# GpSimd adds the output bias of the first and last attention phase, and makes the arriving norm of the last

## The edit

`add_bias` is new: GpSimd adds the bias, now held in all 128 partitions, to a tile of tokens in place, after the tile's norm has been read and before VectorE adds the result, which waits for it on a new semaphore. The products with the top row are gone from `final` in both phases. In the last phase `norm` moves from VectorE's program to GpSimd's; the first norm comes behind the first two tiles' deviations and further gathers there.

```diff
--- before.py
+++ after.py
@@ -1280,6 +1280,13 @@
     return isinstance(j, int) and j in which
 
 
+def add_bias(core, pool, i, bias):
+
+    done, at = core.attention_signals.done, core.attention_signals.at()
+    pool.wait_ge(done["normed"], at["normed"] + i + 1)
+    core.nc.gpsimd.tensor_tensor(core.x[:, i, :], core.x[:, i, :], bias, ALU.add).then_inc(done["biased"], 1)
+
+
 def add_to_x(core, link, j, result, stats):
 
     V = core.nc.vector
@@ -1295,7 +1302,7 @@
     "ACT": ("emptied", "xt_ready", "exped", "pt_ready", "ot_ready", "qt_ready", "null_ready"),
     "DVE": ("v_ready", "den_ready", "inv_ready", "lowest", "normed", "proj_read", "shifted", "p_scaled", "o_ready", "updated",
             "cleared", "soft_step", "o_step", "add_step", "k_ready", "y_stats", "y_step"),
-    "Pool": ("pool_var", "y_rstd"),
+    "Pool": ("pool_var", "y_rstd", "biased"),
 }
 
 
@@ -1496,7 +1503,6 @@
                 if i < dispatch.FIRST_LATE:
                     dispatch.window_pe(pe, i)
                 mmul(y_ps[:, 0:D], xt[:, i % XT_BUFS0, :], io["w_o"][:, 0, :], start=True, stop=False)
-                mmul(y_ps[:, 0:D], core.top_row[:, :], io["b_o"], start=False, stop=False)
                 mmul(y_ps[:, 0:D], ot[:, :], io["w_o"][:, 1, :], start=False, stop=True).then_inc(done["final"], 1)
 
             for s, v in loaded:
@@ -1575,6 +1581,11 @@
             for j in range(-4, TILES + 1):
                 if tile(j + 6):
                     tokens.rstd_out(pool, j + 6)
+                if j == -3:
+                    for s, v in loaded:
+                        pool.wait_ge(s, v)
+                if tile(j + 3):
+                    add_bias(core, pool, j + 3, io["b_o"])
                 if j == NE + 4:
                     pool.wait_ge(core.slots_cleared, NE * 16)
                 if tile(j - 1):
@@ -1629,6 +1640,7 @@
                 dve.wait_ge(done["final"], at["final"] + i + 1)
                 if i < dispatch.FIRST_LATE:
                     dispatch.window_dve(dve, i)
+                dve.wait_ge(done["biased"], at["biased"] + i + 1)
                 add_to_x(core, Link(dve, done["add_step"], at["add_step"] + i * ADD_STEPS), i, y_ps[:, 0:D], stats)
                 if i < dispatch.FIRST_LATE:
                     dispatch.behind_window_dve(dve, i)
@@ -1674,7 +1686,7 @@
     one = TILES
     core.attention_signals.phase_ends({
         **{name: one for name in ("projected", "scored", "p_turned", "pv_done", "final", "xt_ready", "pt_ready",
-                                  "ot_ready", "normed", "proj_read", "o_ready", "updated", "o_step")},
+                                  "ot_ready", "normed", "proj_read", "o_ready", "updated", "o_step", "biased")},
         "x_turned": one + 5, "lowest": 2 * one, "exped": BANKS0 * one, "cleared": 3, "add_step": one * ADD_STEPS}, 0)
 
 
@@ -2684,8 +2696,8 @@
                 pe.wait_ge(done["add_step"], at["add_step"] + ADD_STEPS * (i - 1) + 1)
                 if i < dispatch.FIRST_LATE:
                     dispatch.window_pe(pe, i)
-                mmul(y_ps[:, 0:D], ot[:, :], io["w_proj"], start=True, stop=False)
-                mmul(y_ps[:, 0:D], core.top_row[:, :], io["b_proj"], start=False, stop=True).then_inc(done["final"], 1)
+                mmul(y_ps[:, 0:D], ot[:, :], io["w_proj"], start=True, stop=True)\
+                    .then_inc(done["final"], 1)
 
             for s, v in loaded:
                 pe.wait_ge(s, v)
@@ -2773,17 +2785,32 @@
         @block.gpsimd
         def _(pool):
             updated = done["updated"], at["updated"]
+
+            def norm(i):
+                pool.wait_ge(done["x_turned"], at["x_turned"] + i - 3)
+                arrivals.rstd_here(pool, i)
+                nc.gpsimd.tensor_scalar(xn[:, i % SLOTS, :], core.x[:, i, :], core.mean_var[:, i, 0:1],
+                                        core.rstd[:, i:i + 1], ALU.subtract, ALU.mult).then_inc(done["normed"], 1)
+
             for i in range(Y_BUFS):
                 arrivals.gather(pool, i)
             for i in range(AHEAD3 - 4):
                 arrivals.rstd_out(pool, i)
                 arrivals.gather(pool, i + Y_BUFS)
+            norm(0)
             pool.wait_ge(core.slots_cleared, (NE + LAST_CLEAR) * 16)
             for j in range(-4, TILES + 1):
+                if tile(j + 5):
+                    norm(j + 5)
                 if tile(j + AHEAD3):
                     arrivals.rstd_out(pool, j + AHEAD3)
                 if tile(j + AHEAD3 + Y_BUFS):
                     arrivals.gather(pool, j + AHEAD3 + Y_BUFS)
+                if j == -3:
+                    for s, v in loaded:
+                        pool.wait_ge(s, v)
+                if tile(j + 3):
+                    add_bias(core, pool, j + 3, io["b_proj"])
                 if tile(j - 1):
                     dispatch.step_pool(pool, j - 1, updated, 2)
             dispatch.last_rows(pool, updated)
@@ -2792,12 +2819,6 @@
         @block.vector
         def _(dve):
             V = nc.vector
-
-            def norm(i):
-                dve.wait_ge(done["x_turned"], at["x_turned"] + i - 3)
-                arrivals.rstd_here(dve, i)
-                V.tensor_scalar(xn[:, i % SLOTS, :], core.x[:, i, :], core.mean_var[:, i, 0:1], core.rstd[:, i:i + 1],
-                                ALU.subtract, ALU.mult).then_inc(done["normed"], 1)
 
             def soften(i):
                 dve.wait_ge(done["scored"], at["scored"] + i + 1)
@@ -2856,12 +2878,9 @@
                 dve.wait_ge(s, v)
             for i in range(AHEAD3 - 4):
                 arrivals.arrive(dve, i)
-            norm(0)
             for j in range(-4, TILES + 2):
                 if tile(j - 2):
                     update(j - 2)
-                if tile(j + 5):
-                    norm(j + 5)
                 if tile(j + AHEAD3):
                     arrivals.arrive(dve, j + AHEAD3)
                 if tile(j + 1):
@@ -3043,8 +3062,7 @@
     out["l0a_b_q"] = column(a["L0_xattn_b_tgt"])
     out["l0a_b_k"] = column(a["L0_xattn_b_src"][:D])
     out["l0a_b_v"] = column(a["L0_xattn_b_src"][D:])
-    out["l0a_b_o"] = np.zeros((P, D), np.float32)
-    out["l0a_b_o"][0] = a["L0_xattn_b_out"]
+    out["l0a_b_o"] = everywhere(a["L0_xattn_b_out"])
     out["l0a_heads"] = c(np.tile(np.repeat(np.eye(BANK_HEADS0, dtype=np.float32), HD0, axis=0), (BANKS0, 1)))
 
     w_kv = a["L1_xattn_Wkv"]
@@ -3075,8 +3093,7 @@
     w_qkv = a["L3_xattn_w_qkv"].T
     out["l3a_w_qkv"] = c(np.concatenate([w_qkv[:, :D][:, by_bank], w_qkv[:, D:2 * D][:, by_bank], w_qkv[:, 2 * D:]], 1))
     out["l3a_w_proj"] = c(a["L3_xattn_w_proj"].T)
-    out["l3a_b_proj"] = np.zeros((P, D), np.float32)
-    out["l3a_b_proj"][0] = a["L3_xattn_b_proj"]
+    out["l3a_b_proj"] = everywhere(a["L3_xattn_b_proj"])
     out["l3a_heads"] = c(np.tile(np.eye(BANK_HEADS, dtype=np.float32), (P // BANK_HEADS, 1)))
     out["l3a_ctx_k"] = c(out["ctx_t"][by_bank, :, 0, :].reshape(P, TILES, 2, S))
     out["l3a_ctx_v"] = np.ones((B, S, H3, HD3 + 1), np.float32)
```

## What the kernel has to compute

```python
# first (L0): keys and values from ctx_2048, 8 heads
cat_tgt = jnp.concatenate([tgt, tgt_update], axis=2)     # tgt = layernorm(x)
return jnp.einsum('btf,of->bto', cat_tgt, W_out) + b_out
...
# last (L3): self attention and given keys, 16 heads
out = jnp.einsum('bhnm,bhmd->bhnd', attn, v)
out = out.transpose(0, 2, 1, 3).reshape(B, N, C)
return out @ w_proj.T + b_proj
...
x = x + _L0_xattn_ref(ctx_2048, _layernorm(x, axis=-1), ...)
x = x + _L3_xattn_ref(_layernorm(x, axis=-1), ctx_2048, ...)
```

## Baseline

| | before |
|---|---|
| median of 3 runs | 1648.13 us (1647.55 to 1650.47) |
| the profiled execution | 1644.55 us, its span 1642.8 us |
| TensorE (PE) busy | 1352.8 us, 82% |
| VectorE (DVE) busy | 1070.1 us, 65% |
| ScalarE (ACT) busy | 763.1 us, 46% |
| GpSimd (POOL) busy | 634.7 us, 39% |

### One profiled run, no edit

The page is one execution under the profiler, slowest core; times in us unless marked ns, Lnnn a source line. Parts: engine busy times, 40 slices in busy tenths (PEclk is TensorE's granted clock), DMA queues, the critical chain, the costliest instruction groups (busy, mean ns, idle before and its releaser), DMA issues. The chain is left out here.

```text
span 1642.8 us, 47975 instructions
## 1 busy us (share of the span) xinstructions
PE 1352.8 (82%) x16850; PEld 1134.1 (69%) x16850; DVE 1070.1 (65%) x3213; ACT 763.1 (46%) x2095; POOL 634.7 (39%) x861
## 2 busy tenths in 40 slices
PE   5999499699999999999499992451896599999766
PEld 4887389577877778777369952450896377777566
DVE  4888553266667667766457656762555599998554
ACT  2555255344444443444036525440443488888433
POOL 2465500412323443422430057576001645644526
PEclk9999789899999999999799995675899699999778
DMA  9950111253444310000013317211232221211142
GB/s 340 383 163 16 33 55 49 58 217 151 175 176 162 150 51 16 31 15 5 24 56 103 94 44 205 69 52 50 75 94 73 56 81 37 59 41 41 45 122 72
DMA packets 122328, 153.49 MB, mean 93 GB/s; under 512 B 24415, under 2 KB 106338, under 8 KB 116592
## 3 DMA queue, kind: packets, MB, share of 16 engines
q1 hardware_dynamic: 106480, 121.77, 22.1%
q0 software_dynamic: 13024, 27.46, 5.4%
q10 hardware_dynamic: 2592, 1.20, 0.3%
HBM read 68.28 MB, written 82.53 MB: 92 GB/s over the span
## 5 line engine op out<-in xcount | busy, mean ns | idle before, releaser
L252 POOL DMA_INDIRECT slots<-carried,dest x160 | 157.4, 984 | 62.5 <-issue 44.5
L1833 PEld LDWEIGHTS l1a_t_ps<-l1a_ctx,s_l1a_w_k 128*128 128x128 f32 x1024 | 118.2, 194 | 25.1 <-issue 25.1
L1833 PE MATMUL l1a_t_ps<-l1a_ctx,s_l1a_w_k 128*128 128x128 f32 x1024 | 124.2, 280 | 0.0
L1823 PE MATMUL l1a_vo_ps<-s_l1a_w_v,l1a_ctx 128*64 128x512 f32 x512 | 116.9, 598 | 0.0
L517 POOL DMA_INDIRECT l3a_y_back<-answers,back x64 | 64.3, 1004 | 135.6 <-DMA answers<-y_sb 119.6
L1932 ACT ACTIVATE l1a_kt<-l1a_t_ps,s_l1a_null_k 128x512 f32<-128x512 f32 x64 | 44.1, 688 | 129.1 <-PE l1a_t_ps L1833 129.1
L2732 ACT ACTIVATE l3a_probs<-l3a_s_ps,l3a_least 128x128 f32<-128x128 f32 x384 | 102.6, 407 | 2.0 <-DVE l3a_least L2806 1.9
L242 POOL TENSOR_SCALAR carried<-carried,mean_var,rstd 128x128 f32<-128x128 f32 x96 | 84.5, 888 | 5.2
L2624 PEld LDWEIGHTS l3a_t_ps<-ident,l3a_probs 128*128 128x128 f32 x512 | 59.6, 147 | 36.3 <-issue 21.8
L2725 ACT ACTIVATE l3a_pt<-l3a_t_ps 128x512 f32<-128x512 f32 x128 | 71.2, 609 | 26.0 <-PE l3a_t_ps L2624 25.2
L2806 DVE TENSOR_REDUCE l3a_least<-l3a_s_ps 128x8 f32<-128x1024 f32 x64 | 74.7, 1209 | 9.8 <-PE l3a_s_ps L2637 9.7
(11 more groups left out here) (465 smaller groups left out, 3801.2 us busy)
## 6 DMA issues: line engine op xcount, KB each, us to landing
last_slots<-l1a_zeros SPq DMA_DIRECT2D x33, 1064.0 KB, 6.9
slots<-l0a_zeros SPq DMA_DIRECT2D x8, 2112.0 KB, 13.0
xs<-slots SPq DMA_DIRECT2D x181, 64.0 KB
answers<-y_sb SPq DMA_DIRECT2D x43, 256.0 KB, 2.3
xs<-last_slots SPq DMA_DIRECT2D x39, 133.0 KB
l0a_ctx<-in_ctx_t SPq DMA_DIRECT2D x32, 128.0 KB, 7.3
l1a_ctx<-in_ctx_t SPq DMA_DIRECT2D x32, 128.0 KB
l2d_ctx<-in_ctx_tok SPq DMA_DIRECT2D x8, 512.0 KB, 6.5
```

The source lines that it names most:

```text
L252: core.nc.gpsimd.indirect_dma_start(core.table[:, :], bass.IndirectOffsetOnAxis(ap=core.dest[:, k, i:i + 1], axis=0), self.sent_rows[:, i, ...
L1823: mm = mmul(vo_ps[h * S:(h + 1) * S, b, :, :], ctx_sb[:, i % SLOTS, half, b * S:(b + 1) * S], io["w_v"][:, half, h * 512:(h + 1) * 512], s ...
L1833: mm = mmul(bank_of("keys", i, half)[:, c * P:(c + 1) * P], io["w_k"][:, part, col:col + P], ctx_sb[:, i % SLOTS, part, :], start=(part == ...
```

## On the chip

The edit hardly moved the run time (+0.25%).

The changed kernel takes 1650.86 us (median of 20 runs, 1642.85 to 1659.17); the kernel before, run beside it, 1646.17 us (20 runs, 1642.86 to 1650.47). The ratio is 1.0025, 95% interval 1.0013 to 1.0037: slower by a quarter of a per cent, some 4 us.

The account below looks back on a forecast made before the run. It took TensorE and VectorE as nearly full in both loops, GpSimd as pacing the last phase's start. First phase -1 to +2 us, last phase's 7 us gain against its losses: net about zero, 1647 us; range 1635 to 1658.

Parts of the forecast that it names:

- the balance: Whole kernel: gains and losses of both phases cancel, net about zero, 1647 us; within 0.2% given 0.27.
- the first phase's net: First attention phase: up to 7 us gained from TensorE, 3 us lost in each of two scatter bursts; net -1 to +2 us.
- GpSimd as the limit of both loops: Rival, both phases: in-order GpSimd costs every tile with scatters or gathers a microsecond or two; 1660 us; any slower end 0.35.
- The start of the last phase: Last phase's start, where GpSimd sets the pace: first norm falls behind four gathers (5 us); 4 us taken as lost.
- The gain of the last phase: Last phase's loop: VectorE sheds 0.348 us a tile, TensorE 0.22; up to 11 us, of which 7 taken.
- The burst of scatters in the last phase: Last phase: GpSimd gains about 1.9 us a tile, reaching over 9 us a tile in the burst; costs 2 to 3 us.

## Review

### Why the prediction was wrong

The main cause of the measured 0.25% is that GpSimd sets the pace at the start of the last phase, and the change gives it more work there: 4.72 us a tile in place of 3.45 us. With only the norms of the first five tiles put back on VectorE, the kernel took 1645.44 us, ratio 0.9997, and the loss was gone. The first phase adds to it: with its change undone as well the kernel took 1639.59 us, ratio 0.9956.

- **The step that failed is the balance: losses that just cancel the gains, no change at 1647 us.** The prediction set 4 us lost at the start of the last phase, -1 to +2 us in the first phase and 2 to 3 us in the last phase's burst of scatters against a gain of 7 us. Four kernels show what came instead: ratio 1.0025 with the whole change, 1.0008 with the first phase undone, 0.9997 with the five norms put back, 0.9956 with both. By the differences the start costs 0.28% to 0.52% (4.6 to 8.6 us) and the first phase 0.17% to 0.41% (2.8 to 6.7 us), while the rest of the last phase gains 0.44% (7.2 us). Each of the four ratios is uncertain by 0.0012 to 0.0021, so the sizes are rough. The terms that were too small are the start and the first phase's net. The likeliest time was 4 us short of the measured 1650.86 us; it was reckoned from the 1648.13 us of three runs before, where twenty give 1646.17 us. The prediction's rival, GpSimd as the limit of both loops (1660 us), came true only in part: in the start of the last phase and in the bursts of the first, not in the last phase's loop.
- **The start of the last phase: right in kind, the wrong step put forward.** The prediction gave it 4 us, since the first norm falls behind four gathers. Putting that norm ahead of them brought the first turned tile back to a wait of 20.21 us but not the time (1650.44 us, ratio 1.0022); GpSimd's sum per tile holds the next tiles instead. The traces show 2.4 to 3.5 us at the first updated tile. Moving five norms back took 0.28% (1.0025 to 0.9997), some 4.6 us, so the term was, if anything, too small. Why the time falls by more than the trace shows at the first tile is not shown.
- **The gain of the last phase: about the right size, for a reason that was only half right.** The prediction took 7 us because VectorE, 94% busy, sheds 0.348 us a tile and TensorE 0.22 us. With the first five norms on VectorE and the first phase as before, the kernel gains 0.44%, about 7 us; the traces' loops differ by 4.1 us in the mean, with 9 us between kernels that have the same loop. Where no tile is disturbed, two tiles take 14.70 us before and 14.50 us after, though VectorE makes two norms less for them. One tile of each pair takes 7.27 us as before: TensorE, its product gone, now waits 0.22 us there for ScalarE's exponentials before it can score (1.7 us of such waits from tile 2 to tile 18 after, 0.2 us before). Only the other tile, 7.43 us before, falls to 7.23 us. So VectorE, though 94% busy, held back every second tile only, and by 0.20 us; then TensorE and ScalarE take over. That makes some 3 us over 32 tiles; where the rest of the 7 us comes from is not shown.
- **The burst of scatters in the last phase: no loss seen.** The prediction put 2 to 3 us on it, with 1.9 us more of GpSimd's work a tile; the norm and the addition measure 1.25 us (0.804 and 0.444 us). From tile 12 to tile 17, over the first eight scatters, the trace of the change takes 37.6 us, that of before 38.3 us. GpSimd still has 33.8 us of waiting for VectorE's arrivals between 1320 and 1530 us (60.1 us before), and TensorE waits only 1.0 us for its norms between 1300 and 1460 us.
- **The first phase: the mechanism held, the net did not.** The prediction saw the additions delaying GpSimd's norm in two bursts of scatters, 3 us each, against a gain of up to 7 us from TensorE's products. Both sizes were too large. The addition takes 0.431 us, not the 0.9 to 1.0 us estimated from GpSimd's one-operand work, and TensorE's waits for GpSimd's norm rose from 3.2 to 7.0 us. But the gain hardly showed: over the seven tiles of the second burst the 0.22 us a tile would be 1.5 us, and with the bias left out altogether they took 34.4 us, with TensorE's product 34.5 to 34.6 us, with GpSimd's addition 35.7 us or more. Even without any bias TensorE waited 5.0 us for GpSimd's norm, more than the 3.2 us with the product: it comes to the same place earlier, and the norm does not. With this phase alone changed the ratio was 1.0015 (0.9999 to 1.0032), about 2.5 us.

GpSimd's extra work did not make VectorE's own instructions slower by anything that matters: between 1300 and 1460 us its reduction of the scores took 1.214 us after and 1.208 us before, its addition of the arriving rows 0.355 and 0.350 us.

What stays open: the two traces do not show a loss of 4 us. For the profiled execution of the change they give a loss of 1.0 us, and that execution is among the shorter of its 20. It is made up of 2.1 us to the last tile of the first phase, 2.7 us between the phases, where the change touches nothing, 3.2 us at the start of the last phase, -7.3 us in its loop and 0.4 us behind it; so a single trace moves by microseconds without a cause in the change. In these runs a longer time goes with a lower mean clock of TensorE: 0.903 at 1642.85 us, 0.891 at 1658.84 us, with a mean of 0.898 over the 20 runs, against 0.902 for 35 runs of the kernel before. Part of that may be the longer start of the last phase, in which TensorE waits: from 1260 to 1320 us its mean granted clock is 0.66 after and 0.72 before, between the levels of 1.2 and 2.4 GHz. But the kernel with only the first phase changed, whose start is that of before, shows 0.69. Whether the lower clock is a part of the cause or goes along with the waits was not tested apart; that TensorE has fewer products does not by itself cost the time, since the kernel with the five norms put back has as few and lost nothing.

The Trainium skill, GPSIMD Engine Reference, section Engine selection, puts two-input elementwise work on GpSimd at about twice VectorE's time and calls one-input work roughly line-rate. Here the two-input addition took 0.431 us against 0.277 us for VectorE's addition of the result to the same tile, 1.6 times, which is not far off. The norm, with one tile as input and two values per partition, took 0.804 us against 0.348 us, 2.3 times; for that the measurement goes the other way and decides.

### What to carry to other kernels

Before work is moved to an engine with spare time, look at the stretches in which that engine sets the pace, not at its mean share: here GpSimd, 39% busy over the span, was without a pause in the start of one phase and nearly so in the bursts of scatters of another. Then leave the moved work where it was for just those tiles: five norms out of 32 made the difference between 0.25% slower and no loss. And an engine at 94% may be the bound by a fraction only: VectorE, relieved of two norms of 0.348 us in two tiles, gave back 0.20 us. Look at what its neighbours wait for once it is relieved.

### What the runs showed of the hardware that was not expected

An addition of two 128x128 float tiles on GpSimd (0.431 us) is faster than a subtraction and product of one such tile with two values per partition (0.804 us), so the time of GpSimd's one-operand work was no measure for it.

Executions of the same program differ by more than the change is worth: 20 of the changed kernel took 1642.85 to 1659.17 us. Of the last phase's loop, single traces of the six kernels with GpSimd's norms in it show 224.2 to 233.5 us. Some of this is seen in TensorE's granted clock. Two stretches of the last phase, before, where the tile updated at 1507 us came 9.0 us after the one before it, and then the same stretches after, where the same tile came after 7.2 us (start and end, length, busy time and instructions of TensorE, its weight loads, VectorE, ScalarE and GpSimd, granted clock, share of the DMA engines, GB/s):

```profile
1496.00:1500.00 4.00, 4.00 (x45) 3.14 (x50) 2.56 (x10) 3.36 (x11) 2.91 (x5) 0.71 0.18 53
1500.00:1504.00 4.00, 3.75 (x46) 2.27 (x32) 2.68 (x3) 2.23 (x7) 0.00 (x0) 0.86 0.09 20
```

```profile
1496.00:1500.00 4.00, 3.53 (x36) 2.17 (x34) 3.83 (x8) 3.20 (x8) 1.94 (x4) 1.00 0.18 37
1500.00:1504.00 4.00, 4.00 (x87) 3.73 (x94) 3.33 (x11) 3.94 (x15) 3.47 (x6) 1.00 0.23 79
```

Before, the clock falls to 0.71 of full speed in the first and 0.86 in the second stretch, so it was at the lower level for a part of each; after, it stays at 1.00. Such a drop did not come at the same tiles in the two traces: the tile updated at 1461.5 us before had a clock of 1.00, and the same tile after, at 1467.4 us, 0.83. Nor is every slow tile a drop: that one took 9.3 us in both.
